# First phase of a fused attention block: token scaling on ScalarE, rotation shared by three engines, and score maxima inside the query units

**Profiler page.** How to read it: one execution, slowest core, us unless ns; L and a number is a source line. 1 busy time by engine, 2 the same in 40 slices (tenths; PEclk the granted TensorE clock), 3 DMA queues, 4 the chain that set the end, 5 groups by cost and what they waited for, 6 DMA issues and landing times. The chain is left out here.

```text
span 577.2 us, 9516 instructions; the slowest of 8 cores (569.3 to 577.2 us)
## 1 busy us (share of the span) xinstructions
PE 476.1 (82%) x3669; PEld 237.0 (41%) x3669; DVE 403.8 (70%) x706; ACT 304.6 (53%) x440; POOL 332.4 (58%) x164
## 2 busy tenths in 40 slices
PE   0569997589549965588999899898998899688997
PEld 0445866266214422234344343444343443225443
DVE  5899999999875899658877767676775775001143
ACT  2455562289119200184767576676775677555400
POOL 1224650339205455497598999899997999700000
PEclk9989999699959979779999999999998999799999
DMA  8991058957888424641000000000000000000321
GB/s 245 308 325 74 9 157 232 332 186 232 220 240 222 105 69 115 182 145 38 2 2 2 21 1 22 1 22 2 3 20 3 22 1 22 1 21 2 146 91 55
DMA packets 26149, 56.23 MB, mean 97 GB/s; under 512 B 6108, under 2 KB 12380, under 8 KB 25848
## 3 DMA queue, kind: packets, MB, share of 16 engines
q1 hardware_dynamic: 26104, 55.63, 31.9%
HBM read 49.14 MB, written 6.41 MB: 96 GB/s over the span
## 5 line engine op out<-in xcount | busy, mean ns | idle before, releaser
L1005 POOL TENSOR_TENSOR prob<-prob 128x1920 f32<-128x1920 f32 (+5 forms) x84 | 192.2, 2288 | 24.1 <-PE p_val L1117 12.1
L1050 ACT ACTIVATE prob<-p_sc,exp_scale 128x512 f32<-128x512 f32 x272 | 167.7, 688 | 72.2 <-PE p_sc L1089 46.0
L874 DVE TENSOR_REDUCE mpart<-p_max 128x1 f32<-128x512 f32 (+3 forms) x263 | 145.3, 612 | 55.3 <-PE p_max L860 36.9
L1089 PE MATMUL p_sc<-qs,ks 98*128 98x512 f16 (+3 forms) x368 | 106.8, 332 | 9.9 <-ACT prob L1050 7.4
L860 PE MATMUL p_max<-ks,qs 96*128 96x512 f16 (+1 forms) x270 | 93.6, 354 | 3.8 <-DVE mpart L874 2.0
L1117 PE MATMUL p_val<-prob,vs 128*32 128x512 f32 (+15 forms) x1024 | 73.5, 403 | 0.0
L1089 PEld LDWEIGHTS p_sc<-qs,ks 98*128 98x128 f16 x368 | 33.8, 99 | 69.7 <-ACT prob L1050 31.9
L764 PE MATMUL acc<-wg,qs 128*128 128x256 f16 x384 | 47.3, 289 | 8.6 <-ACT qs L637 4.6
L834 PE MATMUL acc<-wg,xown 128*128 128x512 f16 x128 | 38.9, 427 | 11.8 <-ACT z L735 7.0
L764 PE MATMUL acc<-xown,w_out 128*128 128x512 f16 x192 | 44.6, 394 | 3.0 <-DVE xown L496 1.7
L380 POOL TENSOR_TENSOR xh<-z,xh 128x1024 f16<-128x1024 f32 x8 | 17.5, 2198 | 51.2 <-ACT xh L628 51.2
(11 more groups left out here) (114 smaller groups left out, 665.7 us busy)
## 6 DMA issues: line engine op xcount, KB each, us to landing
wg<-in_wq SPq DMA_DIRECT2D x16, 512.0 KB, 9.9
z<-in_qw SPq DMA_DIRECT2D x16, 512.0 KB, 5.7
z<-in_x SPq DMA_DIRECT2D x8, 512.0 KB, 13.4
w_out<-in_x SPq DMA_DIRECT2D x8, 512.0 KB, 18.8
pairs<-pair SPq DMA_DIRECT2D x16, 256.0 KB, 2.6
w_out<-in_wo SPq DMA_DIRECT2D x8, 512.0 KB, 13.9
ks<-pairs SPq DMA_DIRECT2D x24, 128.0 KB, 3.6
cs<-in_tables SPq DMA_DIRECT2D x5, 512.0 KB, 6.8
```

Of the source, the lines that this page charges most:

```text
L874: nc.vector.reduce_max(into, bank[:, 0:width], AX.X).then_inc(c["max_taken"], 1)
L1005: nc.gpsimd.tensor_tensor(total, total, prob[:, START[kt]:START[kt + 1]], ALU.add).then_inc(tile_added, 1)
L1050: nc.scalar.activation(prob[:, b * TB:(b + 1) * TB], p_sc[n % BANKS][:, :], ACT.Exp, scale=c["exp_scale"][:, 0:1]).then_inc(exp_done, 1)
L1089: ins = nc.tensor.matmul(out, ks[0:KS, g, kt * P:(kt + 1) * P], rows, start=True, stop=not diagonal)
```

**Starting point.**

| what | us |
|---|---|
| time before, median of 3 | 586.46 |
| the profiled execution's own time | 578.96 |
| its span, slowest core | 577.2 |
| PE busy in the span | 476.1 (82%) |
| DVE busy | 403.8 (70%) |
| ACT busy | 304.6 (53%) |
| POOL busy | 332.4 (58%) |
| last matmul of a key unit ends, first one of a query unit starts | 147.2, 148.94 |
| first gate matmul | 211.13 |
| first score matmul of the attention phase | 273.25 |

**Reference program.**

```python
xn = layernorm(x)                                   # x: 2 x 2048 x 1024, no weights
q = (xn @ Wq.T)  # 32 heads of 32;  k, v = xn @ Wk.T, xn @ Wv.T  # 8 heads of 32
q = q * cos + rotate_half(q) * sin;  k = k * cos + rotate_half(k) * sin
s = softmax(causal(q k^T / sqrt(32))) v             # 4 query heads to a key head
gate = silu(xn @ (qw * sw).T + bias)                # qw: int32 in -128..127
out = x + (s @ Wo.T) * gate
```

**Patch.**

- `norm` leaves VectorE. ScalarE scales and shifts a token tile itself (`Identity` with scale and bias) ahead of taking its high part; VectorE makes the shift.
- ScalarE no longer evacuates a key or query unit. VectorE multiplies it from PSUM with the cosine and sine tables (which now hold the power of two) and shuffles the sine product; GpSimd adds the two; ScalarE takes the high part; GpSimd the rest.
- The weight chunks are split in the order 4..7, 0..3, so that the four that are still in the ring after the maxima are not loaded again (`wq` and `qw`).
- Query unit 0 waits for the split chunk by chunk, as does the first gate group.
- 12 of the 50 first score maxima move into the last three query units; the others start after one gate group and not two.
- The maxima of `qw` are spread around the last two key rotations and after them; queries are placed by VectorE, each some units later, the last three between the score maxima.

```diff
+SPLIT_ORDER = [(k + RING) % KC for k in range(KC)]
...
             def rope(k, group, table):
...
-                dve.wait_ge(acc_out, group + 1)
-                src = qraw[:, k % 2, :]
-                link(nc.vector.stream_shuffle(rot[:, :], src, swap))
-                nc.vector.tensor_tensor(src, src, cs[:, table % 2, 0, :], ALU.mult)
-                link(nc.vector.tensor_tensor(rot[:, :], rot[:, :], cs[:, table % 2, 1, :], ALU.mult))
-                link(nc.vector.tensor_tensor(src, src, rot[:, :], ALU.add))
-
-                wait(dve, pair_stored[k % 2], 16 * (k // 2))
-                link(nc.vector.tensor_copy(pair[:, k % 2, 0, :], src))
-                nc.vector.tensor_tensor(pair[:, k % 2, 1, :], src, pair[:, k % 2, 0, :], ALU.subtract).then_inc(pair_done, 1)
+                dve.wait_ge(group_done, group + 1)
+
+                wait(dve, pair_done, k - 1)
+                wait(dve, rope_ready, k)
+                src = acc[group % ACC][:, :]
+                link(nc.vector.tensor_tensor(by_sine[:, :], src, cs[:, table % 2, 1, :], ALU.mult))
+                nc.vector.tensor_tensor(qraw[:, k % 2, :], src, cs[:, table % 2, 0, :], ALU.mult).then_inc(acc_rotated, 1)
+                wait(dve, rope_added, k)
+                nc.vector.stream_shuffle(rot[:, :], by_sine[:, :], swap).then_inc(rope_ready, 1)
...
+            def rope_sum(k):
+
+                pool.wait_ge(rope_ready, k + 1)
+                nc.gpsimd.tensor_tensor(qraw[:, k % 2, :], qraw[:, k % 2, :], rot[:, :], ALU.add).then_inc(rope_added, 1)
+
+            def pair_rest(k):
+
+                pool.wait_ge(rope_added, k + 1)
+                pool.wait_ge(pair_high, k + 1)
+                nc.gpsimd.tensor_tensor(pair[:, k % 2, 1, :], qraw[:, k % 2, :], pair[:, k % 2, 0, :],
+                                        ALU.subtract).then_inc(pair_done, 1)
...
+                act.wait_ge(tiles_known, n + 1)
+                nc.scalar.activation(xin(nb, t), xin(nb, t), ACT.Identity, scale=rstd[:, nb % 2, t:t + 1],
+                                     bias=shift[:, nb % 2, t:t + 1]).then_inc(ln_done, 1)
...
-            for g in range(HKV):
+            dve.wait_ge(masks_set, 1)
+            for g in range(1, HKV):
+                for n in early_maxima(g):
+                    take_maximum(nc, dve, c, p_max, n)
                 rope(NB * KU + g, Q_GROUP + g, NB)
-            dve.wait_ge(masks_set, 1)
-            for n in range(FIRST_PIECES):
+                if g >= PLACED_BEHIND:
+                    place_queries(g - PLACED_BEHIND)
+            for n in range(EARLY, FIRST_PIECES):
                 take_maximum(nc, dve, c, p_max, n)
+                if (n - EARLY) % 5 == 4 and (n - EARLY) // 5 < PLACED_BEHIND:
+                    place_queries(HKV - PLACED_BEHIND + (n - EARLY) // 5)
...
+                    if split and a_ + b_ == 0:
+                        pe.wait_ge(split, SPLIT_ORDER.index(k) + 1)
```

More of the change, by code:

```diff
@@ L138 @@
 GATES = 2 * TT
-GATES_ALONE = 2
+GATES_ALONE = 1
+PLACED_BEHIND = 3
+EARLY_UNITS = 3
+EARLY_EACH = 5
+EARLY = EARLY_UNITS * (EARLY_EACH - 1)
 ACC = 3
@@ L142, with loads_of_slot, early_maxima, is_rope_group @@
 UNITS = NB * KU + HKV
+SPLIT_ORDER = [(k + RING) % KC for k in range(KC)]
+def loads_of_slot(n):
+    return n // RING + (1 if n < KC else 0)
+def early_maxima(g):
+    lo = max(g - HKV + EARLY_UNITS, 0) * (EARLY_EACH - 1)
+    return range(lo, lo + EARLY_EACH - 1) if g >= HKV - EARLY_UNITS else ()
+def is_rope_group(group):
+    return Q_GROUP <= group < GATE_GROUP or (group < Q_GROUP and group % (KU + TT) >= TT)
+def same_kind_until(group):
+    return sum(is_rope_group(n) == is_rope_group(group) for n in range(group + 1))
 def first_phase(nc, c, a):
@@ L159, in xin @@
         return z[:, t, :] if nb in (0, NB - 1) else rows_q[:, (nb - 1) * TT + t, :]
-    units = [(kind, M_Q, k) for kind in ("max", "split") for k in range(KC)]
-    late_units = [(kind, M_G, k) for kind in ("max", "split") for k in range(KC)]
+    units = [("max", M_Q, k) for k in range(KC)] + [("split", M_Q, k) for k in SPLIT_ORDER]
+    late_units = [("max", M_G, k) for k in range(KC)] + [("split", M_G, k) for k in SPLIT_ORDER]
     MAXIMA = (M_Q, M_O, M_G)
@@ L227, in first_phase, with split_at @@
         block = stack.enter_context(nc.Block())
+        def split_at(k):
+            return KC + SPLIT_ORDER.index(k)
         def ring_chunk(n):
@@ L242, in wait_chunk_used @@
             else:
-                wait(eng, wq_split if m == M_Q else gate_split, k + 1)
+                wait(eng, wq_split if m == M_Q else gate_split, SPLIT_ORDER.index(k) + 1)
         @block.sync
@@ L328, in _ @@
                         load_late(n)
-                if nb < NB - 1:
-                    for n in range((nb + 1) * RING, (nb + 2) * RING):
+                if nb == 0:
+                    for n in range(RING, 2 * RING):
                         load_chunk(n)
@@ L334, in _ @@
                 if nb == NB - 1:
-                    for n in range(RING, 3 * RING):
+                    for n in range(3 * RING, 4 * RING):
+                        load_chunk(n)
+                    for n in range(RING, 2 * RING):
                         load_late(n)
@@ L344, in _ @@
             sp.dma_start(bias, a["bias"]).then_inc(bias_in, 16)
-            for n in range(3 * RING, 4 * RING):
-                load_late(n)
             for g in range(HKV):
@@ L350, in _ @@
                 load_unit(NB * KU + g - 1)
+                if 0 < g < 3:
+                    for n in (3 * RING + 2 * g - 2, 3 * RING + 2 * g - 1):
+                        load_late(n)
             load_unit(NB * KU + HKV - 1)
@@ L381, in rest @@
                                         ALU.subtract).then_inc(rest_done, 1)
+            def rope_sum(k):
[6 more added lines that the diff above has]
+                                        ALU.subtract).then_inc(pair_done, 1)
             def wq_rest(k):
-                pool.wait_ge(wq_high, k + 1)
-                nc.gpsimd.tensor_tensor(wq[:, 1, k, :], ring_chunk(units.index(("split", M_Q, k))), wq[:, 0, k, :],
+                n = split_at(k)
+                pool.wait_ge(wq_high, n - KC + 1)
+                nc.gpsimd.tensor_tensor(wq[:, 1, k, :], ring_chunk(n), wq[:, 0, k, :],
                                         ALU.subtract).then_inc(wq_split, 1)
@@ L390, in _ @@
                 rest(n)
[L392 to L398, removed]
+            for nb in range(NB - 1):
+                if nb:
+                    for t in range(TT):
+                        rest((nb + 1) * TT + t)
+                rope_sum(nb * KU)
+                pair_rest(nb * KU)
+                rope_sum(nb * KU + 1)
+                if nb == NB - 2:
+                    wq_rest(SPLIT_ORDER[0])
+                pair_rest(nb * KU + 1)
+                if nb == 0:
+                    pool.wait_ge(kv_split, 2)
+                    pool.wait_ge(pair_done, KU)
+                    pool.memset(ks[3 * DH:P, :, :].rearrange("p g t -> p (g t)").bitcast(F32), M_UNIT_TWICE).then_inc(rows_set, 1)
+                    pool.wait_ge(rows_set, 1)
+            for k in SPLIT_ORDER[1:]:
                 wq_rest(k)
+            for m in range(KU):
+                k = (NB - 1) * KU + m
+                rope_sum(k)
+                pair_rest(k)
             def gate_rest(k):
-                n = late_units.index(("split", M_G, k))
+                n = split_at(k)
                 raw = ring_g[:, n % RING, :]
-                pool.wait_ge(gate_high, k + 1)
+                pool.wait_ge(gate_high, n - KC + 1)
                 nc.gpsimd.tensor_tensor(wg[:, 1, k, :], raw, wg[:, 0, k, :], ALU.subtract).then_inc(gate_split, 1)
[L406 to L413, removed]
+            for g in range(HKV):
+                rope_sum(NB * KU + g)
+                pair_rest(NB * KU + g)
+                for k in SPLIT_ORDER[2 * g:2 * g + 2]:
                     gate_rest(k)
-                place_queries(g)
             pool.wait_ge(bias_in, 16)
@@ L474, in deviations @@
                 link(ins)
-                var, inverse, step_ = mv[:, lo:hi, 1], rstd[:, lo:hi], newton[:, lo:hi]
+                mean, var = mv[:, lo:hi, 0], mv[:, lo:hi, 1]
+                inverse, step_ = rstd[:, nb % 2, lo:hi], newton[:, lo:hi]
+                wait(dve, ln_done, (nb - 1) * TT)
                 link(nc.vector.tensor_scalar(var, var, EPS, None, ALU.add))
@@ L484, in deviations @@
                                                         in1=step_, op0=ALU.mult, op1=ALU.mult))
-            def norm(nb, t):
-                nc.vector.tensor_scalar(xin(nb, t), xin(nb, t), mv[:, t, 0:1], rstd[:, t:t + 1], ALU.subtract,
-                                        ALU.mult).then_inc(ln_done, 1)
+                nc.vector.scalar_tensor_tensor(out=shift[:, nb % 2, lo:hi], in0=mean, scalar=-1.0, in1=inverse,
+                                               op0=ALU.mult, op1=ALU.mult).then_inc(tiles_known, hi - lo)
             def own_columns(nb):
```

(82 more changed lines are left out.)

36 lines of the change are left out of this document (21 added, 15 removed).

**Effect.** The edit saved 4.6% of the run time.

The changed kernel takes 563.34 us in the median of its four runs; beside it the kernel before takes 585.52 us. Two of the four runs (567.56 and 571.92 us) had cores at a lower granted clock, as had many executions of every kernel on the chip that later ran the last three experiments, so the ratio is that of the other two (559.11 and 557.56 us), and what is said of that chip compares cores in one range of the clock. The ratio is 0.9543, with a 95% interval of 0.9486 to 0.9599, so it is faster by 4.6%, some 27 us (22 us between the medians).

What follows compares the result with a forecast made beforehand. Ahead of attention, VectorE was taken to set the pace, with nothing bound by TensorE's arithmetic. Terms of 12 + 7 + 12 = 31 us off 586.46 gave 555 us, range 538 to 573.

Steps and rivals of the forecast that it cites:

- First term: Key stage: TensorE's wait for exponents ending at 107 us vanishes as token scalings leave VectorE; 12 us with lower clock.
- Second term: Ahead of query unit 1: the 11.8 us wait for maxima of the gate weights shrinks, four reloads gone; 7 us.
- Third term: Tail before attention: shorter VectorE rotations move up the last query's placing, the weight's split and attention's start; 12 us.
- The way to the other side: Rotations: GpSimd's in-order sums hold TensorE's banks, placing between maxima delays attention; about 590 us, chance 0.04 for slower by over 1%.

Runs made afterwards that it cites:

- the last three experiments: Changed kernel with rotation undone and ScalarE's late chunks behind query units 4 and 5, 578.42 us; kernel before with new rotation alone, 579.26 us; changed kernel itself, 572.05 us.

**Why the prediction was right, and which terms were mis-sized.**

**The main cause is the rotation.** The change took the evacuation from ScalarE, let VectorE multiply straight out of PSUM, and gave the sum, the high part and the rest to GpSimd and ScalarE. With this part undone in the changed kernel (and ScalarE's late weight chunks moved out of the way of its evacuations), 12.5 of 21.8 us were lost; put on the kernel before, with VectorE placing the queries and nothing else of the change, it brought 14.2 of 21.8 us (mean spans of cores 4 and 5 in one range of the granted clock; 9.0 and 8.0 of 15.3 us on cores at a lower one). That is 52 to 65% of the gain (46 and 48% by the kernels' own median times on that chip). VectorE's work on rotations fell from 97.8 to 33.7 us. Which part of the rotation's change counts, fewer operations on VectorE or products that GpSimd does not stretch, no run separated.

**Direction, size and range held.** 555 us was forecast, in a range of 538 to 573, and 563.34 us came, a ratio of 0.9543, some 27 us. The sum of three terms was 31 us; in the two profiled executions they come to 22.8 us at the start of attention, and the first term makes up most of the difference.

**First term, 12 us for the key stage, was mis-sized: 4.8 us came.** It rested on the token scalings leaving VectorE, and the wait for exponents at 107 us (9.8 us) did vanish; from the third block's value tiles to the last key unit 13.9 us were gained. But those tiles started 9.1 us later than before, a loss that the forecast did not count. Some 3.4 us of it were there at the second block: ScalarE now scales a tile and then takes its high part, and with VectorE scaling again that block started 3.3 us earlier. Behind that, GpSimd's fill of the key rows, 6.92 us, now lay in front of the third block's token rests (TensorE waited 3.31 us and the next 12 matmuls took 3.85 us and not 2.75). With the fill moved ahead, the stretch between the two blocks was some 4 us shorter and the second block came as much later; so the fill is a likely cause, but no run got the time back. The scalings themselves were worth little: put back on VectorE they moved the last key unit by 1.9 to 2.2 us against the runs beside it, and the start of attention by nothing that can be told, and the wait at 107 us stayed away. The 11.48 us that the forecast read as the price of four scalings were mostly a meeting with GpSimd: one of the four took 7.49 us (0.81 in the median) beside its fill, and four others together took 2.98 us.

**Second term, 7 us for the wait ahead of query unit 1, for the exponents of the gate weight: 4.8 us came.** The wait fell from 11.8 to 3.6 us as forecast in kind, and part of it went into query unit 0, which now runs in steps behind the reloads of its weight and lasts 12.6 us for 5.35.

**Third term, 12 us for the tail: 13.2 us came, in the main by the way that was named.** The forecast was that shorter rotations end soon behind their matmuls, so that the last placing of a query and the start of attention move up. From the meeting of those exponents to the start of attention it took 105.3 us and takes 92.1 us in the mean. VectorE's lag behind the last query matmul fell from 25.2 to 3.3 us, and the last query is placed 18.8 us earlier on the slowest core; TensorE's wait for ScalarE ends 6.5 us behind that placing in both kernels, and attention starts 29.5 us behind it where it was 32.0 (30.3 and 29.7 us on one core of a later chip, with the new rotation undone and in place). That this placing holds the start is read from these rows; no run moved the placing alone. The wait of 7.0 us for ScalarE stayed at 6.5 us, as was said; the wait of 7.8 us for maxima, which was to go, is 2.5 us. The short lag is not the rotation's doing alone: with the rotation undone it was 6.2 us on that core, and most of the loss was there when the query units ended, 11.3 us later. What else shortened the lag was not tried by itself; that VectorE and no longer GpSimd places the queries is one candidate.

**The way to the other side was there and stayed cheap.** The fear was that GpSimd, in order, would hold TensorE's banks through its sums, and that placing the last queries between the maxima would delay attention. GpSimd does hold others: VectorE waited 10.0 us for its sums in three waits, ScalarE 39.3 us in twelve. TensorE's banks were not held by it: VectorE frees a bank with its two products, before GpSimd begins, and TensorE shows no wait for a bank of a rotation. The placing between the maxima did cost: the last query is placed 13.9 us behind the end of the last rotation, where it was 9.4 us, some 4.5 us given back.

**What stays open.** Some 35 to 48% of the gain belongs to the rest together. Taking the 12 maxima out of the query units (0.9636), scaling on VectorE (0.9675) and moving the fill (0.9646) each came out within 2.1 us of one another in the start of attention, but the changed kernel did not run on that chip, so a loss of 1% in each can't be excluded. The reloads that were saved, VectorE's placing and the later order of ScalarE's weight chunks were not tried alone.

**What to carry to other kernels.**

When VectorE and GpSimd both work from SBUF, look at the longest duration of an operation beside its median: where they differ, reading one operand from PSUM, or giving the second half of a chain to another engine, can take more time away than its share of the instructions (here some 29 us were in the operations that left and some 35 us in the stretching). Let the engine that frees the matmul's bank be one that has nothing slow queued in front of it: with the evacuation back on ScalarE behind a reloaded weight chunk, ScalarE stood still for 14.0 us and TensorE for 15.5. And when work moves to an in-order engine, look for what that engine already did at that place: a fill that TensorE did not wait for came to lie in front of rests that it did wait for (3.31 us).

**What the hardware showed that was not expected.**

An operation of VectorE that meets GpSimd can be passed over by several of its instructions in a row. The kernel before has one product that took 10.47 us (0.69 in the median). This is GpSimd's timeline beside it, where the product runs from 196.18 to 206.65 us:

```profile
195.59 2.42 POOL L409 COPY qs<-xh 96x2048 f16<-96x2048 f16 x1 [13.32 <-DMA xh<-pairs]
197.98 4.20 POOL L404 TENSOR_TENSOR wg<-z,wg 128x1024 f16<-128x1024 f32 x2
202.12 1.89 POOL L409 COPY qs<-cs 96x2048 f16<-96x2048 f16 x1
203.97 4.64 POOL L404 TENSOR_TENSOR wg<-z,wg 128x1024 f16<-128x1024 f32 x2
```

Five instructions lie beside it with hardly a gap, and it ends inside the last merged row. With the fill of 6.92 us, which reads nothing, moved beside VectorE's statistics, an operation of 0.17 us took 5.32 us. Products with two SBUF inputs, casts and scalings were among the long ones. Products with one operand in PSUM, shuffles and reductions were never long: 0.67 to 0.69 us for all 32 products of the changed kernel, among them those at 151, 167, 183 and 191 us, which lie beside GpSimd's rests of the weights. The Trainium skill, "SBUF — State Buffer", section "SBUF: two separate sides", says that a VectorE instruction in a 2-port perf mode, or one with two SBUF inputs (the latter only against a GpSimd instruction that reads SBUF), and a GpSimd instruction take a shared pair of ports exclusively, each for a whole instruction. The trace agrees that products with two SBUF inputs are held (the long ones took 1.4 to 10.47 us) and those with one in PSUM are not (0.69 us), and it shows a hold across several instructions.
